# The semaphore count that the row sums' matmuls of an attention kernel wait for

**Profile.** One profiled execution on the slowest core, in us unless ns is written; L12 is line 12 of the kernel. 1 busy time (PEld: TensorE's weight loads), 2 busy tenths in 40 slices (PEclk: granted clock), 3 DMA queues, 4 the chain that ended last, 5 costly groups with the idle time before them and its releaser, 6 DMA issues. The chain is left out here.

```text
span 4141.4 us, 54140 instructions
## 1 busy us (share of the span) xinstructions
PE 3990.3 (96%) x17552; PEld 2763.9 (67%) x17552; DVE 1928.8 (47%) x2504; ACT 1735.4 (42%) x1908; POOL 1869.3 (45%) x782
## 2 busy tenths in 40 slices
PE   6999999999988999999999999999999999988999
PEld 5889888898874555555555555555555555546887
DVE  5222212212115655565665665665565566652332
ACT  3212112122115555555555555555555555541111
POOL 1000000000004777777777777777777777770000
PEclk9999999999997999999999999999999999998999
DMA  5333333423335544555544444445555544425554
GB/s 200 124 121 127 138 113 131 145 96 142 108 110 138 126 123 126 128 126 127 124 122 122 122 122 122 122 122 127 128 128 126 125 125 122 116 59 198 193 187 157
DMA packets 446207, 540.51 MB, mean 131 GB/s; under 512 B 237965, under 2 KB 288141, under 8 KB 445001
## 3 DMA queue, kind: packets, MB, share of 16 engines
q1 hardware_dynamic: 446152, 539.79, 45.7%
HBM read 312.02 MB, written 227.26 MB: 130 GB/s over the span
## 5 line engine op out<-in xcount | busy, mean ns | idle before, releaser
L747 DVE TENSOR_REDUCE half_max<-aux 128x1 f32<-128x512 f32 x1504 | 1011.7, 688 | 885.1 <-PE aux L844 865.1
L635 POOL TENSOR_TENSOR prob_sum<-prob_sum,prob 128x1024 f32<-128x1024 f32 x576 | 1371.5, 2411 | 23.3 <-POOL q_lo L477 18.4
L697 ACT ACTIVATE prob<-ps_s 128x1024 f32<-128x1024 f32 x768 | 781.7, 1025 | 826.6 <-PE ps_s L868 807.0
L879 PE MATMUL ps_o<-prob,v 128*64 128x512 f32 x3072 | 743.6, 605 | 0.0
L844 PE MATMUL aux<-k_hi,q_hi 128*128 128x512 f32 x1504 | 579.1, 411 | 2.4 <-DVE half_max L747 2.4
L610 POOL MEMSET offs<- 128x128 f32 x1 | 0.2, 204 | 1198.1 <-POOLq L67 1198.1
L868 PE MATMUL ps_s<-q_hi,k_hi 128*128 128x512 f32 x1536 | 501.1, 407 | 19.5 <-ACT prob L697 19.5
L868 PE MATMUL ps_s<-q_max,k_lo 128*128 128x512 f32 x1536 | 482.3, 395 | 0.0
L632 POOL TENSOR_TENSOR prob_sum<-prob 128x1024 f32<-128x1024 f32 x96 | 227.3, 2390 | 559.3 <-PE aux L900 529.6
L868 PE MATMUL ps_s<-q_lo,k_hi 128*128 128x512 f32 x1536 | 478.4, 392 | 0.0
L347 PE MATMUL ps_qkv<-x_hi,w_hi 128*128 128x512 f32 x1152 | 449.7, 390 | 10.3 <-issue 9.2
(11 more groups left out here) (84 smaller groups left out, 4604.8 us busy)
## 6 DMA issues: line engine op xcount, KB each, us to landing
rel_d<-offs SPq DMA_DIRECT2D x96, 512.0 KB, 2.9
q_hi_d<-out_slots SPq DMA_DIRECT2D x96, 256.0 KB, 2.1
q_lo_d<-out_slots SPq DMA_DIRECT2D x96, 256.0 KB, 2.3
k_hi_d<-out_slots SPq DMA_DIRECT2D x96, 256.0 KB, 2.1
k_lo_d<-out_slots SPq DMA_DIRECT2D x96, 256.0 KB, 2.3
v_d<-out_slots SPq DMA_DIRECT2D x128, 192.0 KB, 2.1
qp<-q_hi_d SPq DMA_DIRECT2D x48, 512.0 KB, 6.3
qp<-q_lo_d SPq DMA_DIRECT2D x48, 512.0 KB, 7.9
```

Of the source, the lines that this page charges most:

```text
L635: nc.gpsimd.tensor_tensor(prob_sum[:, e, :], prob_sum[:, e, :], prob[:, e, kb % SLOTS, :], ALU.add).then_inc(sums[e], 1)
L697: nc.scalar.activation(prob[:, e, kb % SLOTS, :], ps_s[:, e, :], ACT.Exp).then_inc(exp_done, 1)
L747: nc.vector.reduce_max(half_max[:, t:t + 1], aux[:, (t % 2) * HALF:(t % 2 + 1) * HALF], AX_X).then_inc(max_done, 1)
L879: mm = nc.tensor.matmul(ps_o[own[e], cols], v[s][:, kb, own[e]], prob[:, e, kb % SLOTS, cols], start=(kb == 0), stop=(kb == KB - 1))
```

**Starting point.**

| what | value |
|---|---|
| time of the kernel before, median of 3 runs | 4141.29 us (4140.77 to 4145.56) |
| time of the profiled execution | 4143.49 us |
| its span in the profile | 4141.4 us |
| TensorE matmuls, busy | 3990.3 us (96%) |
| VectorE, busy | 1928.8 us (47%) |
| GpSimd, busy | 1869.3 us (45%) |
| ScalarE, busy | 1735.4 us (42%) |
| mean granted TensorE clock | 0.989 |
| row sums' matmuls, line 900: records from | 1347.8 to 3683.7 us |
| GpSimd's `prob_sum`, line 632, idle until the row sums were done | 529.6 us |

**Reference program.**

```python
def reference(x, qkv_w, qkv_b, proj_w, proj_b, rel_pos_h, rel_pos_w):
    B, Hs, Ws, DIM = 8, 32, 32, 768
    NH, HD = 12, 64
    y = group_norm(x, 32)
    qkv = (y @ qkv_w.T + qkv_b).reshape(B, Hs * Ws, 3, NH, HD).transpose(2, 0, 3, 1, 4)
    q, k, v = qkv[0], qkv[1], qkv[2]
    q5 = q.reshape(B, NH, Hs, Ws, HD)
    rel_h_attn = einsum('bnhwc,hkc->bnhwk', q5, get_rel_pos(Hs, rel_pos_h))
    rel_w_attn = einsum('bnhwc,wkc->bnhwk', q5, get_rel_pos(Ws, rel_pos_w))
    bias = rel_h_attn[..., :, None] + rel_w_attn[..., None, :]
    scores = einsum('bnqd,bnkd->bnqk', q, k) * HD ** -0.5 + bias.reshape(B, NH, Hs * Ws, Hs * Ws)
    out = einsum('bnqk,bnkd->bnqd', softmax(scores), v)
    return x + merge_heads(out) @ proj_w.T + proj_b
```

**Patch.** The wait of the row sums' matmuls on `offs_out` is set two counts lower. For the row sums of pair n, which run in pair n + 1, the count goes from all four chunks of pair n + 3 copied to the first three copied. Nothing else is changed; the first row maximum of a pair still waits for all four chunks.

```diff
--- before.py
+++ after.py
@@ -883,7 +883,7 @@
             def denominators(n):
 
                 if before(n, NIT - 3):
-                    pe.wait_ge(offs_out, 8 * (n + 4))
+                    pe.wait_ge(offs_out, 8 * (n + 3) + 6)
                 if before(n, NIT - 1):
                     pe.wait_ge(max_t_done, n + 2)
                 for e in range(2):
```

**Outcome.** The edit hardly moved the run time (-0.13%).

The changed kernel took 4137.45 us (median of 22 runs) where the kernel before, run beside it, took 4142.98 us (22 runs): the ratio is 0.9987, with a 95% interval of 0.9981 to 0.9993. That is 5.5 us, or 0.12 us for each of the 45 row sums that carry the changed wait. The interval alone would allow a gain of 3 to 8 us. The profiled execution took 4139.26 us, with a span of 4137.2 us.

The account below looks back on a forecast made before the run. TensorE works nearly all the time, but the scores behind the row sums are bound by ScalarE's exponential after the fourth copy. The one gain, 45 x 0.14 = 6 us, led to a forecast of 4135.5 us, within 4130 to 4142.5.

Parts of the forecast that it names:

- an effect within 0.2%: Whole kernel: time changes by no more than 0.2%, chance 0.68; faster by over 0.2% had 0.24, slower 0.08.
- Little of the 0.78 us lies on the path: TensorE's idle time ahead of the row sums: it moves behind them and shrinks by only 0.14 us a pair.
- The gain of 0.14 us a pair: Scores behind the row sums: start at 2417.65 instead of 2417.79 us; 45 x 0.14 = 6 us, or 0.15%, gained.
- GpSimd's earlier release: GpSimd, waiting for the row sums: released earlier, but waits idle there and then needs the same exponential; no gain given.
- The way to the other side: ScalarE's fourth copy beside the row sums: stretches from 1.03 to 1.12 us, exponential as much; 3 us lost, 4144 us; slower 0.08.

**Why the prediction was right.**

The forecast was 4135.5 us, from a gain of 6 us of 4141.3, with an effect within 0.2% as the likeliest case; measured were 4137.45 us beside 4142.98 us, a gain of 5.5 us (ratio 0.9987, 0.9981 to 0.9993). Most of the 2 us between forecast and time come from the kernel before, which took 1.7 us more beside the changed one than in the three runs that the forecast started from. That the gain agrees to half a microsecond is in part luck, since the interval of the ratio allows 3 to 8 us; the starts read from the traces are the firmer evidence.

**The main cause.** The row sums' matmuls waited until ScalarE had copied the fourth and last chunk of a pair's offsets, and with the change they wait for the third. The wait that this lifts was 0.78 us a pair. But the scores that follow the row sums need an exponential which ScalarE starts only when it has finished that fourth copy. In the changed kernel that exponential ended at 2415.03 us of the span and the scores started at 2415.09, after 0.67 us of idle time behind the row sums. The idle time changed its place and the way to the scores became 0.12 us shorter; 45 x 0.12 = 5.4 us accounts for the measured gain.

**"Little of the 0.78 us lies on the path".** This was right. With the row sums cut to a quarter of their columns, which took 0.65 us a pair off them, the kernel before fell by about 7 us and not by 29, and the changed kernel with the same cut took 4137.51 us, no less than without it.

**The gain of 0.14 us a pair.** The prediction let the scores start 0.05 us after the exponential, where they had started 0.19 us after it. The 0.05 us were read from the start of other scores in the same profile, which had waited for an exponential alone. Measured were 0.06 us, and the fourth copy ahead of the exponential took 0.01 us longer. So the term came out as 0.12 us, which is the difference between 5.4 and 6 us.

**GpSimd.** The prediction gave nothing for GpSimd's earlier release, since it then needs the same exponential. This was right too: between 1,400 and 3,600 us GpSimd waited 499.2 us for the row sums before, and waits 505.8 us for the exponential in the changed kernel.

**Why there was anything to gain.** The prediction took from the rows that the row sums started late after the fourth copy, and didn't say why. It is the order of the waits. The row sums had four of them, and the one that ended last, the fourth copy's, stood first. TensorE's sequencer still had an arithmetic instruction and a semaphore instruction to go through after the copy's end, and the row sums started 0.24 us after it. With that wait moved to the end and the old count kept, the row sums started 0.05 us after the copy, and the kernel took 4137.85 us beside 4144.76 us (ratio 0.9984, 0.9975 to 0.9993), the same as with the change. With three further waits behind it, the kernel took 4148.92 us beside 4144.50 us (ratio 1.0011, 1.0002 to 1.0020). In this kernel, the change gained no more from the third chunk's count than a change of the waits' order does.

**The way to the other side.** The fear was that the fourth copy, with the row sums now running beside it in the neighbouring bank, would stretch from 1.03 to 1.12 us, and the exponential as much. The copy took 1.04 us and the exponential 1.02 us as before.

**What the count is worth once the path is another.** With ScalarE's exponential put ahead of the fourth copy, the kernel took 4184.91 us with the old count and 4133.17 us with the new one. With both exponentials of that block and the copy of the row sums ahead of the fourth copy, and the first two row maxima waiting for their own banks, it took 4108.07 us (ratio 0.9911, 0.9896 to 0.9925), less than the kernels before and after the change. With the old count that last order couldn't run at all, as the code shows (no run was made): the row sums would wait for the fourth copy, and ScalarE would take it only after copying the row sums. So the change is a precondition of that order, and its own 5.5 us are the small part of the 36 us.

**What to carry to other kernels.**

A wait that is lifted is worth only the distance to the next wait behind it, so follow the waiting engine one step further: if the next instruction needs work that the same foreign engine does right after the copy you no longer wait for, the idle time only moves, and that engine's order has to change as well. Among several waits of one instruction, put the one that ends last at the end, and look at the sequencer's instructions for what is left behind it. Where one buffer of two banks serves several users, let each wait for what stood in its own bank: by itself it may gain little, but it lets the other engine do its copies in the order of need.

**What the runs showed of the hardware.**

Waits that are already met aren't free when they stand behind the one that ends last. Three of them, written once more there, became one more semaphore instruction of TensorE's sequencer and added 0.11 us to the start of a matmul (0.35 us after the copy that it waited for instead of 0.24 us). A wait standing last let the matmul start 0.05 us after that copy. The Trainium skill, "Perfetto Trace Analysis", section "Identifying Dependency Chains", says that an instruction waiting on several engines may have further semaphore instructions put ahead of it for the additional conditions. The trace agrees: between the fourth copy's end at 2416.56 us and the row sums' start at 2416.80 us it shows a semaphore instruction of 51 ns, besides an arithmetic instruction of 32 ns.

Emptying one bank took 1.04 us while the row sums wrote the neighbouring one, and 1.03 us when TensorE stood idle for half of it. That isn't shown for every such overlap: where the fourth copy ran beside the first row maximum, which writes the neighbouring bank too, it took 1.13 us, and what stretched it there wasn't looked into. The Trainium skill, "Perfetto Trace Analysis", section "Matmuls", recommends rotating matmul groups through PSUM banks so that emptying one overlaps the next group's matmuls. The 1.04 us agree with that; as long as ScalarE's order stayed, the overlap gained only 0.12 us a pair.
